# A gather stage whose first row numbers are found on their own, and whose gathers wait for row numbers instead of mixing weights

### What is the reference?

```python
q = (hidden @ Wq.T).reshape(b, t, 2, HEADS, 64)              # HEADS = 4
sim = einsum('pbthn,hkpn->pbthk', q, keys)                    # 128 keys on each of two sides
sx, ix = top_k(sim[0], 8)
sy, iy = top_k(sim[1], 8)
all_scores = (sx[..., :, None] + sy[..., None, :]).reshape(b, t, HEADS, 64)
all_indices = (ix[..., :, None] * 128 + iy[..., None, :]).reshape(b, t, HEADS, 64)
scores, pk = top_k(all_scores, 8)
indices = take_along_axis(all_indices, pk, axis=-1)           # the row numbers
w = einsum('btd,bthkd->bthk', hidden, down_embed[indices])
w = silu(w) * softmax(scores, axis=-1)                        # the mixing weights
experts = einsum('bthk,bthkd->btd', w, up_embed[indices])
out = silu(hidden @ Wg.T) * (hidden @ Wu.T) @ Wd.T + experts
```

### What was edited?

`first_picks` finds the row numbers of head 0 of tile 0 alone, from the same similarities, and raises `pk_first`; after it `best_keys`, `best_pairs` and `experts` run for that tile as before, over all four heads. `experts` writes the row numbers of all heads but that one (for the other tiles, of all heads) and raises `pk_index` right there, ahead of the mixing weights. GpSimd waits for `pk_first` before the first eight gathers and for `pk_index` before the others, and no longer for `pk_routed`, which ScalarE still waits for.

```diff
             def _(pool):
                 nc.gpsimd.memset(V[:, :, :], 0.0).then_inc(s["padded"].sem, 1)
                 for t in range(NT):
-                    pool.wait_ge(s["pk_routed"].sem, s["pk_routed"].at(t + 1))
+                    if t == 0:
+                        pool.wait_ge(s["pk_first"].sem, s["pk_first"].at(1))
+                    else:
+                        pool.wait_ge(s["pk_index"].sem, s["pk_index"].at(t + 1))
                     for h in range(HEADS):
+                        if t == 0 and h == 1:
+                            pool.wait_ge(s["pk_index"].sem, s["pk_index"].at(1))
                         if t:
...
+                def first_picks():
+                    dve.wait_ge(s["pk_sime"].sem, s["pk_sime"].at(1))
+                    for p in range(2):
+                        e = VE.max(sx[:, p, 0, :], sim[:, 0, p * 2, :])
+                    link(e)
+                    for p in range(2):
+                        e = VE.max_index(ix[:, p, 0, :], sx[:, p, 0, :], sim[:, 0, p * 2, :])
+                    link(e)
+                    VE.tensor_copy(ixf[:, :, 0, :], ix[:, :, 0, :])
+                    link(VE.tensor_tensor(sums[:, 0, :, :], sx[:, 0, 0, :].unsqueeze(2).broadcast_to([P, TOPK, TOPK]),
+                                          sx[:, 1, 0, :].unsqueeze(1).broadcast_to([P, TOPK, TOPK]), ALU.add))
+                    link(VE.max(sc[:, 0, :], flat(0)))
+                    link(VE.max_index(pk[:, 0, :], sc[:, 0, :], flat(0)))
+                    VE.tensor_scalar(pi[:, 0, 0, :], pk[:, 0, :], 3, None, ALU.arith_shift_right)
+                    link(VE.tensor_scalar(pi[:, 1, 0, :], pk[:, 0, :], 7, None, ALU.bitwise_and))
+                    link(VE.tensor_copy(pf[:, :, 0, :], pi[:, :, 0, :]))
+                    for p in range(2):
+                        e = VE.tensor_tensor(oh[:, p * HEADS, :, :], w["iota"].unsqueeze(1).broadcast_to([P, TOPK, TOPK]),
+                                             pf[:, p, 0, :].unsqueeze(2).broadcast_to([P, TOPK, TOPK]), ALU.is_equal)
+                    link(e)
+                    for p in range(2):
+                        e = VE.tensor_tensor(oh[:, p * HEADS, :, :], oh[:, p * HEADS, :, :],
+                                             ixf[:, p, 0, :].unsqueeze(1).broadcast_to([P, TOPK, TOPK]), ALU.mult)
+                    link(e)
+                    for p in range(2):
+                        e = VE.tensor_reduce(ef[:, p, 0, :], oh[:, p * HEADS, :, :], AX.X, ALU.add)
+                    link(e)
+                    link(VE.scalar_tensor_tensor(ef[:, 0, 0, :], ef[:, 0, 0, :], float(KEYS), ef[:, 1, 0, :], ALU.mult, ALU.add))
+                    VE.tensor_scalar(IDX[:, 0, 0:TOPK], ef[:, 0, 0, :], float(EXPERTS - 1), None, ALU.min).then_inc(s["pk_first"].sem, 1)
+                    dve.wait_ge(s["pk_first"].sem, s["pk_first"].at(1))
...
                     link(VE.scalar_tensor_tensor(ef[:, 0, :, :], ef[:, 0, :, :], float(KEYS), ef[:, 1, :, :], ALU.mult, ALU.add))
 
-                    VE.tensor_scalar(IDX[:, t, :].rearrange("p (h k) -> p h k", h=HEADS),
-                                    ef[:, 0, :, :], float(EXPERTS - 1), None, ALU.min)
+                    own = 0 if t else 1
+                    VE.tensor_scalar(IDX[:, t, own * TOPK:].rearrange("p (h k) -> p h k", k=TOPK),
+                                    ef[:, 0, own:, :], float(EXPERTS - 1), None, ALU.min).then_inc(s["pk_index"].sem, 1)
                     dve.wait_ge(s["pk_prob"].sem, s["pk_prob"].at(t + 1))
...
+                first_picks()
                 for t in range(2):
                     best_keys(t)
                     best_pairs(t)
```

More of the change, by code:

```diff
@@ L112 @@
            "pk_down", "pk_dots", "pk_gate", "pk_mix", "pk_diag", "pk_used", "pk_ycopy", "pk_yturn", "pk_yadd", "pk_dadd",
-           "padded_v", "q_clear", "k_clear", "laid_q", "laid_k", "put0", "put1", *(f"laid_a{n}" for n in range(4)), "sc_done", "mx_done", "mt_done", "mt_copied", "st_done", "ex_done", "av_done", "av_free",
+           "padded_v", "q_clear", "k_clear", "pk_first", "pk_index", "laid_q", "laid_k", "put0", "put1", *(f"laid_a{n}" for n in range(4)), "sc_done", "mx_done", "mt_done", "mt_copied", "st_done", "ex_done", "av_done", "av_free",
            "at_done"]
@@ L3505, in _ @@
                 s["dve_chain"].base += link.n
-        for k, n in dict(pk_q=NT, pk_qe=NT, pk_sim=NT, pk_sime=NT, pk_cent=NT, pk_prob=NT, pk_routed=NT, pk_up=STEPS,
+        for k, n in dict(pk_first=1, pk_index=NT, pk_q=NT, pk_qe=NT, pk_sim=NT, pk_sime=NT, pk_cent=NT, pk_prob=NT, pk_routed=NT, pk_up=STEPS,
                          pk_silu=STEPS, pk_hid=STEPS, pk_part=STEPS - STEPS // FT, pk_down=STEPS // FT, pk_dots=STEPS,
```

### What did one profiled run look like?

The page is one execution under the profiler, slowest core; times in us unless marked ns, Lnnn a source line. Parts: engine busy times, 40 slices in busy tenths (PEclk is TensorE's granted clock), DMA queues, the critical chain, the costliest instruction groups (busy, mean ns, idle before and its releaser), DMA issues. The chain is left out here.

```text
span 2756.1 us, 37344 instructions
## 1 busy us (share of the span) xinstructions
PE 2108.4 (76%) x13171; PEld 1389.4 (50%) x13177; DVE 1655.9 (60%) x4425; ACT 959.2 (35%) x1790; POOL 853.9 (31%) x807
## 2 busy tenths in 40 slices
PE   6987679886887864876689675878778787678786
PEld 3544369744544442652354334666666666535332
DVE  2753411176654677436574766677887877536686
ACT  0242324310440421222034472344444444334343
POOL 1001132250000037441000005777777777203000
PEclk9999679998998967997899896889989898879998
DMA  9200157347008153643500107222222222130000
GB/s 236 78 21 3 60 195 263 118 98 193 20 22 214 34 214 139 224 127 136 109 17 20 76 0 191 71 60 63 59 55 64 58 68 61 36 90 1 0 0 31
DMA packets 135561, 242.90 MB, mean 88 GB/s; under 512 B 42336, under 2 KB 80352, under 8 KB 128872
## 3 DMA queue, kind: packets, MB, share of 16 engines
q1 hardware_dynamic: 70335, 128.79, 16.2%
q0 software_dynamic: 56416, 102.76, 12.6%
q10 hardware_dynamic: 8640, 9.19, 1.2%
HBM read 267.52 MB, written 70.25 MB: 123 GB/s over the span
## 5 line engine op out<-in xcount | busy, mean ns | idle before, releaser
L3014 POOL DMA_INDIRECT L2f_G<-in_L2f_table,L2f_idx x512 | 533.7, 1042 | 174.7 <-issue 153.0
L3365 DVE CUSTOM_DVE_ANT_0 L2f_junk<-L2f_G,L2f_X 128x256 bf16<-128x256 f32 x512 | 182.6, 421 | 133.4 <-DMA L2f_G<-in_L2f_table,L2f_idx 133.2
L3089 PE MATMUL psum<-L2f_G,L2f_diag 128*128 128x256 f32 x768 | 185.4, 393 | 0.0
L3089 PEld LDWEIGHTS psum<-L2f_G,L2f_diag 128*128 128x128 f32 x768 | 150.0, 198 | 33.1 <-issue 9.5
L3066 PE MATMUL psum<-xT,L2f_mw 128*128 128x256 f32 x512 | 136.0, 414 | 9.1 <-DVE L2f_h L3371 9.0
L1192 PE MATMUL psum<-constb 128*128 128x256 bf16 x512 | 92.0, 283 | 62.9 <-PEq L994 39.1
L3229 ACT ACTIVATE L2f_diag<-const,L2f_actd 128x128 f32<-128x128 f32 x400 | 123.9, 388 | 29.5 <-DVE L2f_actd L3379 29.5
L2364 POOL DMA_INDIRECT picks_x<-L1f_rows,L1f_put x64 | 71.0, 1110 | 190.9 <-DVE L1f_sm L2577 171.7
L3066 PEld LDWEIGHTS psum<-xT,L2f_mw 128*128 128x128 f32 x512 | 107.4, 212 | 29.5 <-DVE L2f_h L3371 11.1
L3222 ACT ACTIVATE L2f_actd<-L2f_dots 128x9 f32<-128x9 f32 (+1 forms) x64 | 13.4, 210 | 282.7 <-DVE L2f_dots L3365 282.7
L3076 PE MATMUL psum<-L2f_h,L2f_mw 128*128 128x256 f32 x256 | 73.7, 414 | 44.4 <-DVE L2f_acc L3415 44.4
(11 more groups left out here) (667 smaller groups left out, 4961.9 us busy)
## 6 DMA issues: line engine op xcount, KB each, us to landing
L1f_we<-in_L1f_w SPq DMA_DIRECT2D x32, 384.0 KB, 9.5
picks_x<-zeros SPq DMA_DIRECT2D x16, 544.0 KB, 8.9
L1f_xe<-picks_x SPq DMA_DIRECT2D x32, 272.0 KB, 3.0
picks_y<-zeros SPq DMA_DIRECT2D x16, 512.0 KB, 6.5
L2f_G<-in_L2f_table,L2f_idx POOLq DMA_INDIRECT x512, 2.8
slots_x<-zeros POOLq DMA_DIRECT2D x8, 512.0 KB, 8.0
L1f_wb<-in_L2x_w SPq DMA_DIRECT2D x1, 4096.0 KB, 12.1
L1f_g<-picks_y SPq DMA_DIRECT2D x8, 512.0 KB, 12.2
```

The source lines that it names most:

```text
L3014: nc.gpsimd.indirect_dma_start(out=G[:, h, k, :], out_offset=None, in_=ins["L2f_table"], in_offset=bass.IndirectOffsetOnAxis(ap=IDX[:, t, ...
L3089: mm = nc.tensor.matmul(ps[:, MIX + t % 2, 0:D], diag[:, i % 2, k, :], row[:, D:2 * D], start=(h == 0 and k == 0), stop=(h == HEADS - 1 an ...
L3365: e = VE.tensor_tensor_reduce(out=junk[:, k, :], in0=row[:, 0:D], in1=X[:, t % 3, :], scale=1.0, scalar=0.0, op0=ALU.mult, op1=ALU.add, ac ...
```

### How fast was the old version?

| | |
|---|---|
| median of 3 runs | 2759.33 us (2757.91 to 2769.3) |
| the profiled execution's own time | 2757.93 us |
| its span | 2756.1 us |
| TensorE matmul busy | 2108.4 us (76%) |
| VectorE busy | 1655.9 us (60%) |
| ScalarE busy | 959.2 us (35%) |
| GpSimd busy | 853.9 us (31%) |
| mean granted TensorE clock | 0.878 of full speed |

### What happened to the run time?

New time over old: 0.998, so close to no change.

The changed kernel takes 2755.84 us (median of 22 runs, 2749.78 to 2762.22), the kernel before 2761.79 us (22 runs). The ratio is 0.998, with a 95% interval of 0.9971 to 0.9989: about 5.5 us less, between 3.0 and 8.0. The forecast was 2752.7 us with a range of 2746 to 2759.5, and a gain of 6.6 us.

The account below looks back on a forecast made before the run. The prediction took GpSimd's issue of 512 gathers as the stage's bound. A 3.9 us search for head 0 would start the first gather 6.6 us earlier: 2759.3 - 6.6 = 2752.7 us, range 2746 to 2759.5.

Parts of the forecast that it names:

- The limit: In the changed stage, GpSimd issues 512 gathers, one every 1.34 us; an earlier first gather moves the end by the same amount.
- head 0's search: On VectorE before the first gather: about 3.9 us for one head alone, so the first gather starts some 6.6 us earlier.
- the maxima and index searches of head 0: On VectorE before the first gather: two maxima and two index searches replace eight of each, about 1.0 us instead of 3.9.
- the step over pairs: On VectorE before the first gather: shrinks from 2.8 us to an estimated 1.4 us for one head.
- the one-hot part: On VectorE before the first gather: 2.6 us with wide operands becomes about 1.5 us of small linked operations.
- No gap behind head 0: At head 1's first gather: other heads' numbers ready at 1680.5 us, head 0 keeps GpSimd busy to 1682.2, no gap.
- the added work: On VectorE: 3.9 us more delays the second tile's routing and first dot product, but idle time gives it back.
- idle time of 133 us: On VectorE before its dot products: 133.2 us of waiting for gathers to land.
- The strongest way to the other side: At the second tile: weight-load collisions and late dots make GpSimd wait for buffers, losing 6.6 us and 3 more, 2762 us.
- The prediction's other fear: At the early gathers: they collide with the weight loads, part of the case ending at 2762 us.

### Why was the prediction right?

**The limit was named rightly.** The prediction said that GpSimd, which issues 512 gathers one every 1.34 us, bounds the stage, and that the end moves with the first gather. It does, in both directions: with the first gather 6.5 us sooner the kernel took 5.5 us less, with the same added work but the old wait (first gather 4.1 us later) 3.9 us more, with a pure delay on GpSimd ahead of the train (first gather 11.7 us later than before) 8.8 us more (5.0 to 12.4), and with first-tile row numbers that need no routing (first gather 18.7 us sooner, one gap of 5.1 us later) 15.2 us less. This is the main cause of the outcome: the changed kernel's first gather starts 13.1 us after the stage's opening memset instead of 19.5, and the 686 us of gathers behind it are as long as they were.

**The size was right.** The sum was 3.9 us for head 0's search, a first gather 6.6 us sooner, and 6.6 us off the time. Measured were 4.1 us, 6.5 us and 5.5 us (3.0 to 8.0). The estimate of the search was built by operation, and each part held: 1.0 us was forecast for the maxima and index searches of head 0 and 1.2 measured, 1.4 for the step over pairs and 1.4 measured, 1.5 for the one-hot part and 1.5 measured. The time itself was forecast 3.1 us too low, 2.5 us of it because the kernel before takes 2761.79 us in 22 runs and not the 2759.3 us of the first three.

**No gap behind head 0.** Forecast was that the other heads' numbers come 1.7 us ahead of need (1680.5 against 1682.2). They come 1.2 us ahead (1686.78 against 1687.99 us). That they are flagged ahead of the mixing weights is worth almost nothing: with the old flag put back behind the search, head 1 idled 0.26 us and the time stayed (ratio 0.998 again). The earlier flag without the search moved the first gather by 1.1 us and had the ratio 1.0003 (0.999 to 1.0017).

**VectorE gave the added work back, nearly all of it.** The prediction said so from its idle time of 133 us. Six useless operations more (4.3 us) did not change the time (ratio 0.9981), and neither did 1.5 us of repeated work taken away (0.998). But the reason is a narrower one than total idle time: the work must be over before the second tile's first gather wants head 0's buffer. In the kernel before TensorE was done with that buffer 12.7 us ahead of the gather (1708.15 to 1720.86 us), in the changed one 5.2 us (1714.48 to 1719.71 us):

```profile
1707.56 0.59 PE L3089 MATMUL psum<-weights,L2f_diag 128*128 128x256 f32 x2
1720.86 1.00 POOL L3014 DMA_INDIRECT L2f_G<-in_L2f_table,L2f_idx  x1 [0.31 <-issue]
```

```profile
1713.89 0.59 PE L3094 MATMUL psum<-weights,L2f_diag 128*128 128x256 f32 x2
1719.71 1.13 POOL L3019 DMA_INDIRECT L2f_G<-in_L2f_table,L2f_idx  x1 [0.30 <-PE psum L3094]
```

The strongest way to the other side that was named was this very wait. It did not come, and it is near: with 14.4 us of useless VectorE work GpSimd idled 7.9 us right there, and the kernel took 4.1 us more than before (0.3 to 7.7). What VectorE does beside the gathers is also not wholly free: while those operations ran, a gather took 1.15 us instead of 0.95. In the trace of the changed kernel the first tile's 32 gathers took 42.2 us, in that of the kernel before 41.4. The prediction had no such loss in its sum; at 0.8 us or less it is too small to be seen in the time.

**Weight loads did no harm to the pace.** The prediction's other fear, that the early gathers collide with the weight loads, hardly arises in the changed kernel: of 5.1 MB of weights 4.9 have landed before its first gather. It arises where the gathers need no row numbers and start 0.8 us after the memset: there the 5.1 MB land beside the first sixteen gathers, whose rows take a median of 7.7 us to land, and GpSimd still spends 0.94 to 1.03 us on each. In the changed kernel most of the first gathers occupied GpSimd for 0.95 us while their rows took a median of 5.5 us to land. The Trainium skill (Perfetto Trace Analysis, section DMA Instruction — SWDGE (GPSIMD)) says that the profiler's end of such an instruction is the end of making descriptors, not of moving data; by that rule a slow landing does not lengthen the instruction, and the trace agrees, with 0.95 us beside 5.5 us.

**What was not foreseen** is what lies next. Head 0's similarities still stood behind those of all heads. With TensorE and ScalarE sending head 0 ahead as well, the first gather started 8.6 us after the memset and the kernel took 2748.16 us in six runs, 14.4 us less than before by the measured ratio (9.4 to 19.6) and 11.2 us by the medians, beside the 10.9 us by which its first gather is sooner.

### What carries over to other kernels?

Where one engine issues a long train at its own pace, the latency up to its first item is paid nearly in full, and only that item's inputs matter: cut the first piece small enough on every engine of the chain, and as long as the small piece keeps the issuer busy the rest may take its normal path. Extra work for it is free up to the first buffer that the train wants back; read that slack at the one place where it is needed, since total idle time does not show it. An earlier flag for items that are not first bought nothing here.

### What did the runs show of the hardware that was not expected?

The gathers of the first tile start every 1.25 us (0.95 us busy and 0.30 us between), those of later tiles every 1.30 us (1.00 us busy), with longer ones in between in both. Some of the longer ones have a cause that the runs show: with six and with twenty operations of 128x512 in a row on VectorE (two inputs, 0.69 us each), the gathers beside them took 1.15 us and the first of them 1.40 us, and only as long as the operations ran. The first tile's are issued without a bounds check in the code; no run took the check away elsewhere, so it stays open whether it is the cause. DMA engines that were 94% busy from 1680 to 1720 us in the kernel before did not make them slower, nor did 5.1 MB of weights that landed beside the first sixteen gathers when these started at once.

GpSimd's longest waits inside the train, 5.4 us and 7.9 us, appear under "issue", though both end 0.86 to 0.87 us after TensorE's last read of the buffer that the gather overwrites. A wait under that name is not always one without a cause.
